# First experts layer: routing by groups of four tiles, the shared expert moved beside it, the combination unrolled

### Which function is being tuned?

```
router_logits = x @ gate_w
scores = sigmoid(router_logits); scores_b = scores + bias
# per token: the 4 best of 8 groups (sum of a group's two best), then the 6 best experts in them
topk_w = scores of those 6, divided by their sum, times 2.5
# position of each (token, expert) pair in its expert, in token order; valid if below CAP = 48
buf[expert, position] = x[token]                     # only where valid
out = (silu(buf @ w_gate[e]) * (buf @ w_up[e])) @ w_down[e]
y[token] = sum over its 6 experts of topk_w * out[expert, position]   # 0 where not valid
shared = silu(x @ ws_gate) * (x @ ws_up) @ ws_down
x = layernorm(x + y + shared)
```

### What was edited?

Routing is unrolled over 16 tiles in four groups of four. TensorE makes all logits first, then for each group the shared expert's first half, the ranks (0/1 masks in bf16) and the shared expert's second half. VectorE works on whole groups where an instruction takes several tiles; the weights of all tiles are made at the end. GpSimd scatters straight from the token rows, and waits for landing only once, at the end. The shared expert's output plus the residual goes to a new buffer, base, which the combination adds to. The combination is unrolled, gathers with indices from the routing's tensor into four row buffers, takes the layernorm's power for three or four tiles at once (one for the last), writes the normalized rows in place and transposes two tiles per copy. Removed lines are those of the listing above; of the added ones the core is:

```diff
...
+GR = 4
+NGR = NT // GR
+def moe0_route(nc, core, t, route, base, xbuf):
...
+        def rank(n):
+            pe.wait_ge(sel_ready, n + 1)
+            pe.matmul(c_ps[n][:, 0:GR * E0], m_ltb[:, :], selb[:, in_group(n), :], start=True, stop=False)
+            for j in range(n * GR):
+                pe.matmul(c_ps[n][:, 0:GR * E0], onesb[:, :], selb[:, j, :].unsqueeze(1).broadcast_to([P, GR, E0]),
+                          start=False, stop=False)
+            for j in range(GR - 1):
+                mm = pe.matmul(c_ps[n][:, (j + 1) * E0:GR * E0], onesb[:, :],
+                               selb[:, n * GR + j, :].unsqueeze(1).broadcast_to([P, GR - 1 - j, E0]),
+                               start=False, stop=(j == GR - 2))
+            mm.then_inc(ranked, 1)
+        def shared_up(n):
+            if n >= 1:
+                pe.wait_ge(ht_made, n)
+            for out, w in ((gate_ps, wsg), (up_ps, wsu)):
                         for c in range(KC):
+                    mm = pe.matmul(out[0:F0, :], w[:, c, :], core.xT[:, c, n * GR * P:(n + 1) * GR * P],
+                                   start=(c == 0), stop=(c == KC - 1))
+            mm.then_inc(up_made, 1)
+        def shared_down(n):
+            pe.wait_ge(ht_made, n + 1)
+            for j in range(2):
+                m = 2 * n + j
+                if m >= 2:
+                    pe.wait_ge(base_made, m - 1)
+                for k in range(2):
+                    mm = pe.matmul(o_ps[j][:, k * D:(k + 1) * D], ht[n % 2][:, (2 * j + k) * P:(2 * j + k + 1) * P],
+                                   wsd[:, :], start=True, stop=True)
+                mm.then_inc(o_made, 1)
+        pe.wait_ge(gate_in, 32)
+        for n in range(NGR):
+            for k in range(GR):
+                tile = n * GR + k
+                for c in range(KC):
+                    mm = pe.matmul(c_ps[n][:, k * E0:(k + 1) * E0], core.xT[:, c, tile * P:(tile + 1) * P],
+                                   gw_sb[:, c, :], start=(c == 0), stop=(c == KC - 1))
+            mm.then_inc(logits, 1)
+        pe.wait_ge(shared_in, 48)
+        for n in range(NGR):
+            shared_up(n)
+            rank(n)
+            shared_down(n)
...
+        for n in range(NGR):
+            act.wait_ge(logits, n + 1)
+            act.activation(score[:, in_group(n), :], c_ps[n][:, 0:GR * E0].rearrange("p (t e) -> p t e", t=GR),
+                           ACT.Sigmoid).then_inc(scored, 1)
+        act.preload_act_table_set(SILU_SET)
+        for n in range(NGR):
+            act.wait_ge(up_made, n + 1)
+            if n >= 2:
+                act.wait_ge(ht_made, n - 1)
+            act.activation(sg[n % 2][:, :], gate_ps[0:F0, :], ACT.Silu).then_inc(silu_made, 1)
...
+        def choose(n):
+            g = in_group(n)
+            v.wait_ge(scored, n + 1)
+            link(v.tensor_tensor(biased[:, g, :], score[:, g, :], over(bias[:, :]), ALU.add))
+            w = E0 // GRP
+            for k in range(GR):
+                for m in range(GRP):
+                    link.free(v.max(top2[:, k, m, :], biased[:, n * GR + k, m * w:(m + 1) * w]))
+            v.wait_ge(v_chain, link.n)
+            link(v.tensor_tensor(gsum[:, :, :], top2[:, :, :, 0], top2[:, :, :, 1], ALU.add))
+            for k in range(GR):
+                link.free(v.max(gtop[:, k, :], gsum[:, k, :]))
+            v.wait_ge(v_chain, link.n)
+            link(v.memset(gtop[:, :, KGRP:8], DROP))
+            for k in range(GR):
+                link.free(v.match_replace(gfound[:, k, :], gtop[:, k, :], gsum[:, k, :], -DROP))
+            v.wait_ge(v_chain, link.n)
+            link(v.tensor_scalar(gfound[:, :, :], gfound[:, :, :], -DROP, -1e30, ALU.not_equal, ALU.mult))
+            by_group = lambda ap: ap.rearrange("p t (n e) -> p (t n) e", n=GRP)
+            link(v.tensor_tensor(by_group(biased[:, g, :]), by_group(biased[:, g, :]),
+                                 spread(gfound[:, :, :].rearrange("p t n -> p (t n)"), [P, GR * GRP, w]), ALU.add))
+            for k in range(GR):
+                link.free(v.max(etop[:, k, :], biased[:, n * GR + k, :]))
+            v.wait_ge(v_chain, link.n)
+            link(v.memset(etop[:, :, K0:8], DROP))
+            for k in range(GR):
+                link.free(v.match_replace(found[:, n * GR + k, :], etop[:, k, :], biased[:, n * GR + k, :], -DROP))
+            v.wait_ge(v_chain, link.n)
+            v.tensor_scalar(selb[:, g, :], found[:, g, :], -DROP, None, ALU.is_equal).then_inc(sel_ready, 1)
+            link(v.tensor_scalar(sel[:, g, :], found[:, g, :], -DROP, None, ALU.is_equal))
+        def place(n):
+            g = in_group(n)
+            counts = c_ps[n][:, 0:GR * E0].rearrange("p (t e) -> p t e", t=GR)
+            v.wait_ge(ranked, n + 1)
+            link(v.scalar_tensor_tensor(out=found[:, g, :], in0=counts, scalar=CAP - 0.5, in1=sel[:, g, :],
+                                        op0=ALU.is_lt, op1=ALU.mult))
+            link(v.tensor_tensor(slot[:, g, :], counts, over(first[:, :]), ALU.add))
+            link(v.tensor_tensor(slot[:, g, :], slot[:, g, :], found[:, g, :], ALU.mult))
+            for k in range(n * GR, (n + 1) * GR):
+                link.free(v.max(stop8[:, k, :], slot[:, k, :]))
+            v.wait_ge(v_chain, link.n)
+            link(v.tensor_scalar(far[:, g, :], stop8[:, g, :], 0.0, OUT_OF_RANGE, ALU.is_equal, ALU.mult))
+            v.tensor_tensor(out_rows[:, g, :], stop8[:, g, :], far[:, g, :], ALU.add).then_inc(rows_ready, 1)
+        def shared_gate(n):
+            v.wait_ge(silu_made, n + 1)
+            v.tensor_tensor(ht[n % 2][:, :], sg[n % 2][:, :], up_ps[0:F0, :], ALU.mult).then_inc(ht_made, 1)
+        def shared_add(n):
+            for j in range(2):
+                m = 2 * n + j
+                v.wait_ge(o_made, m + 1)
+                v.tensor_tensor(base[:, 2 * m:2 * m + 2, :], core.x_tok[:, 2 * m:2 * m + 2, :],
+                                o_ps[j][:, :].rearrange("p (k d) -> p k d", k=2), ALU.add).then_inc(base_made, 1)
+        for n in range(NGR):
+            choose(n)
+            place(n)
+            shared_gate(n)
+            if n >= 1:
+                shared_add(n - 1)
+        shared_add(NGR - 1)
+        link(v.tensor_copy(route.idx[:, :, :], stop8[:, :, :]))
+        link(v.tensor_tensor(weight[:, :, :], score[:, :, :], sel[:, :, :], ALU.mult))
+        link(v.tensor_reduce(wsum[:, :], weight[:, :, :], AX, ALU.add))
+        link(v.reciprocal(wrec[:, :], wsum[:, :]))
+        link(v.tensor_tensor(weight[:, :, :], weight[:, :, :], spread(wrec[:, :], [P, NT, E0]), ALU.mult))
+        v.wait_ge(wk_zero, 1)
+        for k in range(K0):
+            link(v.tensor_tensor(hit[:, :, :], slot[:, :, :], spread(stop8[:, :, k], [P, NT, E0]), ALU.is_equal))
+            link(v.scalar_tensor_tensor(out=hit[:, :, :], in0=hit[:, :, :], scalar=ROUTE_SCALE, in1=weight[:, :, :],
+                                        op0=ALU.mult, op1=ALU.mult))
+            link(v.tensor_reduce(route.wk[:, :, k], hit[:, :, :], AX, ALU.add))
             @block.gpsimd
             def _(pool):
                 pool.iota(first_i[:, :], pattern=[[CAP, E0]], base=1, channel_multiplier=0).then_inc(first_made, 1)
+        pool.tensor_copy(m_ltb[:, :], core.m_lt[:, :]).then_inc(masks_ready, 1)
+        pool.tensor_copy(onesb[:, :], core.ones[:, :]).then_inc(masks_ready, 1)
+        for tile in range(NT):
+            pool.wait_ge(rows_ready, tile // GR + 1)
+            for k in range(K0):
+                pool.indirect_dma_start(xbuf, bass.IndirectOffsetOnAxis(ap=out_rows[:, tile, k:k + 1], axis=0),
+                                        core.x_tok[:, tile, :], None, bounds_check=SLOTS0,
+                                        oob_is_err=False).then_inc(sent, 16)
+        pool.wait_ge(sent, 16 * NT * K0)
...
+ROW_BUFS = 4
+RSTD = [(0, 4), (4, 8), (8, 12), (12, 15), (15, 16)]
+def moe0_combine(nc, core, route, base, ybuf):
...
+        def power(n):
+            a, b = RSTD[n]
+            pool.wait_ge(var_ready, n + 1)
+            pool.tensor_tensor(rstd[:, a:b], mv[:, a:b, 1], core.mhalf[:, 0:1].broadcast_to([P, b - a]),
+                               ALU.pow).then_inc(rstd_ready, 1)
+        for tile in range(NT):
+            if tile >= ROW_BUFS:
+                pool.wait_ge(y_ready, tile - ROW_BUFS + 1)
+            for k in range(K0):
+                pool.indirect_dma_start(rows[tile % ROW_BUFS][:, k, :], None, ybuf,
+                                        bass.IndirectOffsetOnAxis(ap=route.idx[:, tile, k:k + 1], axis=0)
+                                        ).then_inc(rows_in[tile % ROW_BUFS], 16)
+            if tile in (6, 10, 14):
+                power((tile - 6) // 4)
+        power(3)
+        power(4)
...
+        for j in range(NT // 2):
+            pe.wait_ge(xn_ready, 2 * j + 2)
+            if j >= 2:
+                pe.wait_ge(stored, j - 1)
+            for k in range(2):
+                for c in range(KC):
```

(198 more changed lines are left out.)

65 lines of the change are left out of this document (3 added, 62 removed).

### What does the profiler show before the change?

The page is one execution under the profiler, slowest core; times in us unless marked ns, Lnnn a source line. Parts: engine busy times, 40 slices in busy tenths (PEclk is TensorE's granted clock), DMA queues, the critical chain, the costliest instruction groups (busy, mean ns, idle before and its releaser), DMA issues. The chain is left out here.

```text
span 3691.0 us, 51880 instructions
## 1 busy us (share of the span) xinstructions
PE 2806.0 (76%) x15998; PEld 1897.2 (51%) x16000; DVE 1680.4 (46%) x4078; ACT 1164.2 (32%) x2903; POOL 846.7 (23%) x1074
## 2 busy tenths in 40 slices
PE   5376886424953597979979798897979978889976
PEld 3132333313632465657566565765657666555544
DVE  3495003573335255464644646455464653202226
ACT  3002662100001233433434343333433433443321
POOL 1300000162037031231403214031231400700016
PEclk9577996555555588989989898998989987889998
DMA  3960000002648110010001101011010001522223
GB/s 102 129 177 5 0 0 26 16 11 66 153 103 81 16 61 13 29 40 30 12 13 35 35 29 23 1 46 24 30 23 23 13 13 50 180 89 89 91 83 91
DMA packets 270173, 189.15 MB, mean 51 GB/s; under 512 B 124115, under 2 KB 241635, under 8 KB 270017
## 3 DMA queue, kind: packets, MB, share of 16 engines
q1 hardware_dynamic: 251396, 148.90, 15.4%
q0 software_dynamic: 15360, 31.94, 4.7%
q10 hardware_dynamic: 3264, 6.29, 1.5%
HBM read 127.56 MB, written 69.54 MB: 53 GB/s over the span
## 5 line engine op out<-in xcount | busy, mean ns | idle before, releaser
L1543 PE MATMUL h_pair<-xT,h_w 128*128 128x512 f32 x768 | 359.5, 620 | 12.4 <-DMA h_w<-in_L_attn_Wqkv 12.4
L2009 DVE SCALAR_TENSOR_TENSOR h_kq<-h_pair,l_taps,h_kq 128x1021 f32<-128x1021 f32 (+2 forms) x192 | 245.2, 1280 | 102.3 <-ACT h_kq L1779 97.8
L1993 POOL TENSOR_TENSOR h_temp<-h_temp,h_rms 128x512 f32<-128x512 f32 x64 | 66.5, 1039 | 884.8 <-ACT h_rms L1861 848.0
L1543 PEld LDWEIGHTS h_pair<-xT,h_w 128*128 128x128 f32 x768 | 152.2, 200 | 189.5 <-issue 184.0
L1570 PEld LDWEIGHTS h_pair<-ones,h_temp 128*128 128x128 f32 x1024 | 152.7, 238 | 28.5 <-ACT h_temp L1798 23.8
L1570 PE MATMUL h_pair<-ones,h_temp 128*128 128x1 f32 x1024 | 151.0, 282 | 17.2 <-ACT h_temp L1798 17.2
L1554 PE MATMUL h_pair<-h_w,xT 128*128 128x512 f32 x256 | 132.0, 664 | 16.1 <-DVE h_temp L2009 16.1
L481 PE MATMUL a_sc<-a_qs,a_ks 99*128 x384 | 104.2, 343 | 44.2 <-ACT x_tok L533 18.0
L1692 PE MATMUL h_pair<-h_wo,h_temp 128*128 128x256 f32 x512 | 129.4, 396 | 11.0 <-ACT h_temp L1868 11.0
L1577 PE MATMUL h_pair<-h_kq 128*128 128x256 f32 x512 | 135.9, 428 | 0.0
L2009 DVE SCALAR_TENSOR_TENSOR h_temp<-h_pair,l_taps,h_temp 128x1021 f32<-128x1021 f32 (+2 forms) x96 | 121.5, 1280 | 27.8 <-ACT h_temp L1779 25.6
(11 more groups left out here) (457 smaller groups left out, 6578.1 us busy)
## 6 DMA issues: line engine op xcount, KB each, us to landing
h_de<-l_into SPq DMA_DIRECT2D x8, 2048.0 KB, 7.5
m_x<-a_zero SPq DMA_DIRECT2D x1, 12288.0 KB
x_xg<-m_x SPq DMA_DIRECT2D x96, 128.0 KB, 2.2
m_y<-x_yo SPq DMA_DIRECT2D x96, 128.0 KB, 1.7
qk_parts<-a_parts SPq DMA_DIRECT2D x16, 384.0 KB, 3.7
a_qs<-qk_parts SPq DMA_DIRECT2D x12, 512.0 KB, 58.8
a_ks<-qk_parts ACTq DMA_DIRECT2D x12, 512.0 KB, 59.1
e_wg<-in_L_ffn_w_gate SPq DMA_DIRECT2D x16, 384.0 KB, 3.7
```

Source lines behind the costliest of these rows:

```text
L1543: mm = pe.matmul(to[:, a:a + 512], h_.w[:, ty, c, h * DK:(h + 1) * DK], core.xT[:, c, b * T + a:b * T + a + 512], start=(c == 0), stop=(c ...
L1993: pool.tensor_tensor(h_.og, h_.og, spread(h_.rms[:, :], [P, QH, P]), ALU.mult).then_inc(og_ready, 1)
L2009: step = v.scalar_tensor_tensor(out=to[:, d:T], in0=h_.pair[n][:, 0:T - d], scalar=tap(r, ty, h, k), in1=to[:, d:T], op0=ALU.mult, op1=ALU ...
```

### How long did it take before?

| | us |
|---|---|
| median of 3 runs | 3698.45 (3695.02 to 3703.16) |
| profiled execution, its own time | 3692.74 |
| profiled execution, span | 3691.0 |
| routing: first instruction to start of the last scatter | 699.4 to 869.1 |
| experts stage: first instruction | 880.1 |
| combination: first index copy to last copy of the transposed result | 1059.6 to 1221.2 |
| second attention layer: first instruction | 1228.2 |

### Did it help?

New time over old: 0.9941, so faster.

The changed kernel took 3677.8 us (median of 5 runs, 3672.06 to 3680.71) against 3698.45 us: ratio 0.9941, 95% interval 0.9927 to 0.9956, or 20.6 us less. It was forecast at 3680 us. The profiled execution's span fell from 3691.0 to 3673.5 us.

The account below looks back on a forecast made before the run. GpSimd's scatters, waiting between pairs, set routing's end and transfers bound the combination; 16 us from routing (152 - 122 - 14) + 3 - 1 = 18 us off 3698.5, so 3680 us, range 3663 to 3692.

Parts of the forecast that it names:

- The scatters lose their gaps, 30 us (152 to 122).: Routing: 96 GpSimd scatters at 1.27 us each run without gaps, taking 122 us instead of 152 us.
- The first scatter comes 14 us later.: Routing: logit matmuls (12 us more) and shared matmuls (5 us) stand ahead; partly overlapping VectorE's choosing, 14 us taken.
- the 14 and 5 estimated: Routing: 32 logit matmuls at 0.43 us each, 28 more than before; four shared matmuls before first ranking, 5 us.
- The 5 us for the shared matmuls: Routing: four shared matmuls of 512 columns precede the first ranking, about 1.2 us each at the lower clock.
- The combination's transfers bound it before the change; twelve tiles take 10 us each, before and after; gain 3 us; shared expert and copies were off the path.: Combination: transfers bound it, twelve later tiles keep 10 us each, first four gain 3 us; shared expert and copies off path.
- The batched tail gives back 1 us.: Combination's end: the batched tail gives back about 1 us of the gain.
- The strongest counter-case, the queue fuller and the gathers slower, 12 us per tile.: Combination: fuller DMA queue slows hot-row gathers, 12 not 10 us for twelve tiles, 24 us more, 3705 us; slower 0.06.
- Sum 18 us.: Whole kernel: routing 16 plus combination 3 minus tail 1 gives 18 us off 3698.5.

### Why the time came out as forecast, and which step didn't

**What made the gain: less serial work of VectorE in the routing loop, and direct scatters, whose worth shows only then.** With the grouped routing alone, and the combination and its shared expert left as they were, the kernel took 3677.2 us, as the full change did (3677.8 us). In the old loop a turn of two tiles took 19.56 us. VectorE filled it: 83 small instructions, 14.6 us busy, short gaps between dependent ones, and 0.9 us of waiting for the ranks. GpSimd had 15.3 us of scatters in a turn, so it waited 4.2 to 4.5 us for row numbers at each of the seven later turns. Groups of four brought VectorE to 13 us per four tiles (the first row numbers were written at 728.5 us, the last at 767.5), and the scatters ran without gaps.

Which part did it was taken apart on the old loop (median before: 3696 to 3698 us). Direct scatters with VectorE untouched left the time at 3699.6 us (ratio 1.0003, 0.9990 to 1.0016). Taking the weight lookups out of VectorE's loop, with the wait for landing kept, gave 3687.4 us. Both together gave 3678.0 us, as much as the whole change, with the pairs kept. So VectorE's work paced the old loop, and about half of the gain needs no more than lightening it; the wait for landing stood right behind it and holds the other half back until it goes as well.

Why wide instructions help is in the rows, before and after:

```profile
L797 DVE TENSOR_TENSOR r_biased<-r_score,r_bias x16: 224/225/226, 704.3 to 846.1; 128x64 f32<-128x64 f32 x16
...
L813 DVE TENSOR_TENSOR r_biased<-r_score,r_bias x4: 415/416/426, 711.0 to 755.3; 128x256 f32<-128x256 f32 x4
```

An addition over 64 columns took 0.225 us, over 256 columns 0.42 us, so four tiles cost 0.42 in place of 0.90 us; the two sizes give 0.16 us per instruction whatever its width. The Trainium skill, page "VectorE: DVE Perf Modes", section "The TRN2 errata — SBUF-src ops pay a fixed extra latency per instruction", gives a measured fixed part of about 150 cycles; at that page's 0.96 GHz this makes an estimate of 0.156 us, and the trace's 0.16 us agrees.

Point by point, the forecast and what came:

- *The scatters lose their gaps, 30 us (152 to 122).* Measured 151.0 to 123.5 us, 27.5. Right in mechanism and nearly in size. That the landing wait had to go too wasn't told apart from VectorE's part.
- *The first scatter comes 14 us later.* It came 8.0 us later (26.7 against 18.6 us into the stage). This term was mis-sized. The logits took 13.7 us until the shared matmuls began, and the shared matmuls 5.2 us (720.48 to 725.69), near the 14 and 5 estimated. But VectorE chose the first group wholly while the later logits ran, and waited 8.2 us for the ranks, where in the old loop the choosing for two tiles, 9.4 us (704.34 to 713.75), stood in front of the first row numbers. I had counted 3 us of that overlap. The 5 us for the shared matmuls were right by luck. The forecast took four of them at 1.2 us each, at the lower clock. The trace shows each as two records: the gate's four came 0.87 us apart, and the up's four, after the granted clock had risen from 0.50 to 1.00 of full speed, 0.43 us apart. All at the lower clock would have been 6.9 us (8 x 0.87).
- *The combination's transfers bound it before the change; twelve tiles take 10 us each, before and after; gain 3 us; shared expert and copies were off the path.* The gain was 3.5 us, yet the step is wrong for the kernel before. With the tokens without a slot spread over 128 zero rows, the old combination still took 152.8 us from first gather to last sum (153.3 with one row), so the transfers didn't bound it. Its traces put two things in their place: GpSimd's own 17.7 us per pair, in which it waited for no other engine, and a serial end of 14 us after the last gather, behind which the slow transfers hid. The last pair's copies and shared expert are part of that end, so they weren't off the path either. No run changed these two alone. For the changed kernel it is right: the same spread took its 149.8 to 127.2 us and the whole to 3656.6 us. So the unrolling is worth 25.6 us (152.8 to 127.2) without the hot row, and reads of one row take 22.6 of it back. That two limits stood within 4 us of each other made the number right; that was luck. What would have told them apart was in the old trace: VectorE had waited only 8.4 us in all for gathers, 7.1 of them for the first two tiles.
- *The batched tail gives back 1 us.* From the last sum's start to the last copy it took 1.9 us more, since eight tiles are scaled, turned and copied at the very end (from 1196.59 us); the way to the next layer took 1.5 us less.
- *The strongest counter-case, the queue fuller and the gathers slower, 12 us per tile.* The queue did get fuller (landing up to 25.0 us, median 11.1 against 6.2), but the rate held: 80 GB/s at a share of 0.94, against 82 at 0.89; the late tiles came 9.7 us apart ((1192.79 - 1085.93) / 11).
- *Sum 18 us.* 20.6 measured. Routing gave 19.5 us in place of 16: the first scatter's delay was taken 6 us too large, the gain from the gaps 2.5 us too large. The combination with its tail gave 3.1 us in place of 2. These are parts of one execution of each kernel; such parts outside the change differed by 1.6 to 3.5 us, so the last 2.6 us between forecast and measurement can't be laid to a term.

The shared expert in routing and the unrolled combination together brought nothing here. Routing without the shared expert was 5.8 us shorter (156.4 against 162.2 us), since its four wide matmuls, 5.2 us, stand ahead of the first ranking; the old combination loop, from first gather to last sum, was 3.8 us longer. What the shared expert would cost behind the first ranking wasn't tried.

### What carries over to other kernels?

When a loop alternates between engines, add up each engine's serial work per turn; the larger sum is the pace, and taking a wait away from the smaller one changes nothing until the larger has shrunk (here 0 us first, 9.5 us later). So an edit that was worth nothing alone is worth another run after the next limit has moved. Before calling a stage bound by transfers, look at how long the consumer waited for them: a DMA share of 0.89 with 8.4 us of waiting in 153 was not a bound, though it was the next one. A long wait alone doesn't prove the bound either: in the changed kernel VectorE waited 94.2 us for gathers, and still 71.0 us once they landed in 2.7 us, because GpSimd's issuing then set the pace. Where many indices point at one filler row, give each partition its own: worth 21 us in the changed kernel, nothing in the old one.

### What did the runs show of the hardware?

Gathers that mostly read one row of 1 KB are slow. At most 3072 of the 12288 (token, expert) pairs have a slot (64 experts of 48 rows); the others all read row 0. The DMA queue (packets, MB, share of 16 engines) and the issues (median us to landing) of the changed kernel, from 1100 to 1175 us:

```profile
q0 software_dynamic: 2228, 6.09, 93.2%
...
c_rows<-m_y,m_idx POOLq DMA_INDIRECT x53, 16.0
```

The same with 128 filler rows:

```profile
q0 software_dynamic: 2592, 7.08, 32.0%
...
c_rows<-m_y,m_idx POOLq DMA_INDIRECT x53, 2.7
```

Packet by packet that is 0.50 us against 0.15 us of an engine's time (share x 75 us x 16 engines / packets). The Trainium skill, page "DMA: Bandwidth & Descriptors", section "Latency and other measured facts", gives HBM access as 0.2 us on average and 2 us at high load; no run here measures that latency by itself. In this case the load was lower where packets were slow, 81 GB/s against 95, so it was the shared address and not the load that made them slow. Why one address is slow stays open.

TensorE's granted clock rose in the routing stage because of the shared matmuls: it was 0.50 of full speed (the 1.2 GHz level) from 700 to 720 us, mostly under the logits; 0.60 from 720 to 725 us, where the wide matmuls followed them without a gap; and 1.00 (2.4 GHz) from 725 to 730 us. With the grouped routing but without the shared matmuls it was 0.50 in every window from 720 to 760 us. Over the whole stage the sixteen records of the gate matmuls (512 columns) averaged 1.02 us, and the sixteen of the up matmuls, which have the same size and follow them, 0.59 us. Only the first group's matmuls, 5.2 us, stood on the path.
